# A recommendation tower with nine tables in SBUF in place of ten, on 128 partitions, and another order of unit 0 and of the last unit

## The edit

- Table 12 is gathered as a cold feature, so 9 features are looked up and 17 gathered. The hot tables are stacked and padded to 1024 rows on the host and lie on 128 partitions.
- There are three one-hot buffers; in unit 0 three one-hots are made ahead of three cuts, and ScalarE's parts of the tables come earlier.
- `keep_pace` has a mark for each Gram chunk and each lookup, two gathers to a mark; in unit 0, three to a lookup after the first seven.
- The zeros of `xT` are written by GpSimd in place of VectorE.
- At the end, the layers of units 6 and 7 are interleaved: the second layer of the last unit goes chunk by chunk into `l_ps` and `s_ps` as the first layer's chunks come out.

```diff
-HOT = (2, 3, 6, 8, 9, 12, 22, 23, 24, 25)
+HOT = (2, 3, 6, 8, 9, 22, 23, 24, 25)
-    ONEHOTS = 2
+    ONEHOTS = 3
...
-            if u == UNITS - 1 and i < M1:
+            if u < UNITS - 1:
+                return h_ps[:, 0:UNIT]
+            if i < M1:
                 return g_ps[i // 2][:, 4 * (i % 2):4 * (i % 2) + 2, :].rearrange("m a s -> m (a s)")
-            return h_ps[:, 0:UNIT]
+            return (l_ps, s_ps)[i - M1][:, 0, :]
...
-            for h, f in enumerate(HOT):
-                sp.dma_start(stage[:, h, :], tables[f].rearrange("(p k) d -> p (k d)", k=HOT_ROWS)
+            for h in range(NH):
+                sp.dma_start(stage[:, h, :], hot_tables[h].rearrange("(p k) d -> p (k d)", k=HOT_ROWS)
...
+            for a in range(2):
+                last = pool.memset(xT[:, a, :, FEATS:ROWS], 0.0)
+            last.then_inc(pads_zero, 1)
...
                     if m >= 7:
-                        pool.wait_ge(looked_up, 2 * (m - 7) // 5 + 1)
+                        pool.wait_ge(looked_up, (m - 7) // 3 + 1)
                 elif m % 2 == 0:
                     k = m // 2
-                    if k < 6:
-                        pool.wait_ge(gram_done, 2 * CHUNKS * (u - 1) + (1, 2, 3, 4, 6, 8)[k])
+                    if k < 2 * CHUNKS:
+                        pool.wait_ge(gram_done, 2 * CHUNKS * (u - 1) + k + 1)
                     else:
-                        pool.wait_ge(looked_up, NH * u + k - 5)
+                        pool.wait_ge(looked_up, NH * u + k - 2 * CHUNKS + 1)
...
+            def last_first_part(i):
+                for q in range(PQ):
+                    last = hidden_chunk(UNITS - 1, i, q, False, q == PQ - 1)
+                last.then_inc(h_done, 1)
+            def last_second_part(k):
+                pe.wait_ge(h_cut, M1 * (UNITS - 1) + k + 1)
+                for i in range(M2):
+                    last = second_chunk(UNITS - 1, i, k, k == 0, k == M1 - 1)
+                    if k == M1 - 1:
+                        last.then_inc(h_done, 1)
+            def last_layers():
+                layer(UNITS - 2, M1)
...
                 for i in range(M1):
-                    hidden_chunk(u, i, PQ, True, False)
+                    hidden_chunk(UNITS - 1, i, PQ, True, False)
                 turn_z(TILES - 1)
+                layer(UNITS - 2, M1 + 1)
                 pe.wait_ge(z_cut, TILES)
-                for i in range(M1):
-                    for q in range(PQ):
-                        last = hidden_chunk(u, i, q, False, q == PQ - 1)
-                    last.then_inc(h_done, 1)
+                last_first_part(0)
+                last_first_part(1)
+                last_second_part(0)
+                last_first_part(2)
+                last_second_part(1)
+                last_first_part(3)
+                last_second_part(2)
+                layer(UNITS - 2, M1 + M2)
+                last_second_part(3)
+                layer(UNITS - 1, M1 + M2)
...
             one_hot(0, 0)
+            one_hot(0, 1)
+            one_hot(0, 2)
             dve.memset(zc[:, PAIR_ROWS:], 0.0)
-            for a in range(2):
-                last = dve.memset(xT[:, a, :, FEATS:ROWS], 0.0)
-            last.then_inc(pads_zero, 1)
-            cut_table(0)
-            one_hot(0, 1)
-            cut_table(1)
+            for h in range(3):
+                cut_table(h)
...
+    laid["hot_tables"] = _np.stack([
+        _np.pad(laid[f"tbl_{f}"], ((0, P * HOT_ROWS - laid[f"tbl_{f}"].shape[0]), (0, 0))) for f in HOT])
```

More of the change, by code:

```diff
@@ L13 @@
 P = 128
-HOT = (2, 3, 6, 8, 9, 12, 22, 23, 24, 25)
-HOT_TABLE = 1000
+HOT = (2, 3, 6, 8, 9, 22, 23, 24, 25)
 HOT_ROWS = 8
-HOT_P = HOT_TABLE // HOT_ROWS
 NF = 26
@@ L49, in pair_rows, with dlrm_tower @@
     return out
-def dlrm_tower(nc, dense, ids, hot_ids, tables, w_pairs, w_dense, w_dense2, w2, small, y):
+def dlrm_tower(nc, dense, ids, hot_ids, hot_tables, tables, w_pairs, w_dense, w_dense2, w2, small, y):
     B, D = dense.shape
@@ L60, in dlrm_tower @@
     LAYERS = M1 + M2 + 1
-    HOT_PAIRS = NH // 2
+    PAIRS = (NH + 1) // 2
     assert D == P
@@ L107, in dlrm_tower @@
         ident16 = sb("ident16", [P, P], F16)
-        row_of = sb("row_of", [HOT_P, HOT_ROWS])
+        row_of = sb("row_of", [P, HOT_ROWS])
         emb = sb("emb", [P, 2, NC + 1, D])
         xT = sb("xT", [P, 2, P, ROWS])
-        with nc.sbuf_tensor("stage", [HOT_P, NH, HOT_ROWS * D], F32) as stage:
+        with nc.sbuf_tensor("stage", [P, NH, HOT_ROWS * D], F32) as stage:
             pass
-        hot_low = sb("hot_low", [HOT_P, NH, HOT_ROWS * D], F32R)
-        hot_high = sb("hot_high", [HOT_P, NH, HOT_ROWS * D], F32R)
+        hot_low = sb("hot_low", [P, NH, HOT_ROWS * D], F32R)
+        hot_high = sb("hot_high", [P, NH, HOT_ROWS * D], F32R)
         with nc.sbuf_tensor("ones", [P, P], F32) as ones:
             pass
-        onehot = [sb(f"onehot{i}", [HOT_P, HOT_ROWS, UNIT], F32R) for i in range(ONEHOTS)]
+        onehot = [sb(f"onehot{i}", [P, HOT_ROWS, UNIT], F32R) for i in range(ONEHOTS)]
         zg = [sb(f"zg{a}", [P, FEATS, ROWS]) for a in range(2)]
@@ L315, in spread_indices @@
             def spread_indices(u, c):
-                n = HOT_PAIRS * u + c
+                n = PAIRS * u + c
                 if n == 0:
@@ L321, in spread_indices @@
                 else:
-                    pe.wait_ge(onehot_ready, 2 * n)
-                for a in range(2):
+                    pe.wait_ge(onehot_ready, NH * u + 2 * c)
+                for a in range(min(2, NH - 2 * c)):
                     row = NH * u + 2 * c + a
@@ L331, in look_up @@
                 if h % 2 == 0 and (u or h):
-                    pe.wait_ge(hot_out, HOT_PAIRS * u + h // 2)
+                    pe.wait_ge(hot_out, PAIRS * u + h // 2)
                 if u == 0:
@@ L356, in gram @@
                 if c == 0:
-                    pe.wait_ge(hot_out, HOT_PAIRS * (t // 2 + 1))
+                    pe.wait_ge(hot_out, PAIRS * (t // 2 + 1))
                     pe.wait_ge(emptied, NUMBER["cold", t, RUNS - 1] + 1)
@@ L390, in hidden_chunk, with second_chunk @@
                                 z_high[0:rows, q, :], z_low[0:rows, q, :], start, stop)
+            def second_chunk(u, i, k, start, stop):
+                cols = slice(P * i, P * (i + 1))
+                return in_parts(hidden_place(u, M1 + i), w2_high[:, k, cols], w2_low[:, k, cols], h1_high[:, k, :],
+                                h1_low[:, k, :], start, stop)
             def layer(u, i):
-                out = hidden_place(u, i)
                 n = (LAYERS - 1) * u + i
@@ L402, in layer @@
                         pe.wait_ge(y_copied, u)
-                elif u < UNITS - 1 or i > M1:
+                else:
                     pe.wait_ge(h_ready, n)
@@ L410, in layer @@
                 elif i < M1 + M2:
-                    cols = slice(P * (i - M1), P * (i - M1 + 1))
                     pe.wait_ge(h_cut, M1 * (u + 1))
@@ L415, in layer @@
                     for k in range(M1):
-                        last = in_parts(out, w2_high[:, k, cols], w2_low[:, k, cols], h1_high[:, k, :],
-                                        h1_low[:, k, :], k == 0, k == M1 - 1)
+                        last = second_chunk(u, i - M1, k, k == 0, k == M1 - 1)
                     last.then_inc(h_done, 1)
@@ L421, in layer @@
                     pe.wait_ge(h_ready, (LAYERS - 1) * (u + 1))
+                    pe.wait_ge(y_copied, u)
                     for tile in range(2):
@@ L426, in layer @@
                     last.then_inc(y_done, 1)
-            def last_first_layer():
-                u = UNITS - 1
+            def last_first_part(i):
[10 more added lines that the diff above has]
+                layer(UNITS - 2, M1)
                 pe.wait_ge(out_act, CHUNKS * TILES)
@@ L450, in _ @@
                 look_up(u, 1)
+                turn(even, 1)
                 if u >= 2:
                     layer(u - 2, M1)
-                turn(even, 1)
                 look_up(u, 2)
@@ L478, in _ @@
                     spread_indices(u + 1, 0)
-                look_up(u, 9)
                 turn(odd, 0)
@@ L499, in _ @@
                 gram(odd, 3)
[L500 to L504, removed]
+            last_layers()
         @block.vector
@@ L510, in one_hot @@
                 if h % 2 == 0:
-                    dve.wait_ge(spread, HOT_PAIRS * u + h // 2 + 1)
+                    dve.wait_ge(spread, PAIRS * u + h // 2 + 1)
                 if n >= ONEHOTS:
                     dve.wait_ge(looked_up, n - ONEHOTS + 1)
-                here = s_ps[0:HOT_P, h % 2, :].unsqueeze(1).to_broadcast([HOT_P, HOT_ROWS, UNIT])
-                rows = row_of[:].unsqueeze(2).to_broadcast([HOT_P, HOT_ROWS, UNIT])
+                here = s_ps[0:P, h % 2, :].unsqueeze(1).to_broadcast([P, HOT_ROWS, UNIT])
+                rows = row_of[:].unsqueeze(2).to_broadcast([P, HOT_ROWS, UNIT])
```

(65 more changed lines are left out.)

## The program it belongs to

```python
e = jnp.stack([tbl_0[ids[:, 0]], tbl_1[ids[:, 1]], ..., tbl_25[ids[:, 25]]], axis=1)
combined = jnp.concatenate([dense_features[:, None, :], e], axis=1)
interactions = jnp.einsum('bfd,bgd->bfg', combined, combined)
z = jnp.concatenate([dense_features, interactions[:, iu0, iu1]], axis=1)
h = jnp.concatenate([z, dense_features], axis=1)
h = jnp.maximum(h @ W_top1 + b_top1, 0.0)     # 607 x 512
h = jnp.maximum(h @ W_top2 + b_top2, 0.0)     # 512 x 256
y = h @ W_top3                                # 256 x 1
```

## The kernel as it stood

| what | value |
|---|---|
| time, median of 3 | 434.68 us |
| profiled execution | 435.86 us, span 434.0 us |
| busy: PE, DVE, ACT, POOL | 397.1, 298.8, 190.1, 249.8 us |
| gathers (L299) | 256, mean 0.973 us; unpaced ones in unit 0 take 0.95 us and follow each other after 0.30 us; the two at 10.14 and 20.14 us, where VectorE cut a table (1.23 us), take 1.97 us |
| a gather from issue to landing | median 2.6 us (4.9 us in the first 60 us) |
| one-hots (L517) | 80, mean 2.286 us |
| table transfers | 10 of 500 KB; last landed at 52.0 us |
| last lookup of unit 0 | ends at 58.1 us |
| last Gram chunk of unit 0 | ends at 76.0 us |
| last Gram chunk of unit 7 | ends at 411.5 us |

### Its profile

One profiled execution on the slowest core, in us unless ns is written; L12 is line 12 of the kernel. 1 busy time (PEld: TensorE's weight loads), 2 busy tenths in 40 slices (PEclk: granted clock), 3 DMA queues, 4 the chain that ended last, 5 costly groups with the idle time before them and its releaser, 6 DMA issues.

```text
span 434.0 us, 8172 instructions
## 1 busy us (share of the span) xinstructions
PE 397.1 (91%) x3344; PEld 388.2 (89%) x3344; DVE 298.8 (69%) x290; ACT 190.1 (44%) x411; POOL 249.8 (58%) x263
## 2 busy tenths in 40 slices
PE   0677689889999999999999999999999999999975
PEld 0666589889999999999999999999999999999974
DVE  5776755998678756977588756877587847872631
ACT  2234336344643365424733365334634365345632
POOL 6576656666766565666766565666666665663000
PEclk9978889999999999999999999999999999999999
DMA  5344731112121121111111111211121111111000
GB/s 133 139 152 153 212 108 50 45 50 56 43 50 47 40 54 38 50 51 50 48 51 44 45 48 44 59 41 49 44 56 50 42 47 43 48 42 32 2 2 1
DMA packets 13616, 25.58 MB, mean 59 GB/s; under 512 B 4846, under 2 KB 7614, under 8 KB 13580
## 3 DMA queue, kind: packets, MB, share of 16 engines
q0 software_dynamic: 8192, 16.79, 15.4%
q1 hardware_dynamic: 5292, 8.27, 5.8%
q10 hardware_dynamic: 96, 0.00, 0.0%
HBM read 25.04 MB, written 0.01 MB: 58 GB/s over the span
## 4 chain that ended last, share of the span: by engine, by line
PE 83%; SPq 6%; DMA 6%; DVE 2%; ACT 1%; issue 1%; DVEq 0%
PE l_ps L339 31%; PE g_ps L369 25%; PE t_ps L351 6%; DMA stage<-in_tbl 6%; SPq L252 5%; PE h_ps L381 5%; PE h_ps L383 5%; PE h_ps L382 5%; PE s_ps L326 2%; PE h_ps L424 2%; PE t_ps L377 1%; DVE onehot L517 1%; PE g_ps L381 1%; DVE zf L541 0%; ACT h L721 0%
## 5 line engine op out<-in xcount | busy, mean ns | idle before, releaser
L299 POOL DMA_INDIRECT emb<-in_tbl,idx x256 | 249.0, 973 | 145.4 <-issue 55.9
L517 DVE TENSOR_TENSOR onehot<-s_ps,row_of 125x2048 fp32r<-125x2048 f32 x80 | 180.6, 2286 | 24.8 <-PE s_ps L326 21.9
L369 PE MATMUL g_ps<-xT 128*123 128x108 f32 x1024 | 116.3, 271 | 0.2 <-ACT xT L669 0.2
L369 PEld LDWEIGHTS g_ps<-xT 128*123 128x123 f32 x1024 | 113.5, 187 | 0.6 <-ACT xT L669 0.5
L339 PE MATMUL l_ps<-onehot,hot_low 125*128 125x256 f32 x640 | 97.9, 297 | 13.8 <-DVE hot_low L521 7.8
L339 PEld LDWEIGHTS l_ps<-onehot,hot_low 125*128 125x128 f32 x640 | 84.3, 196 | 16.9 <-DVE hot_low L521 7.8
L339 PE MATMUL l_ps<-onehot,hot_high 125*128 125x256 f32 x640 | 93.5, 291 | 0.0
L339 PEld LDWEIGHTS l_ps<-onehot,hot_high 125*128 125x128 f32 x640 | 86.3, 200 | 0.0
L690 ACT COPY zg<-g_ps 27x216 f32<-27x216 f32 x160 | 52.8, 330 | 46.4 <-PE g_ps L369 45.2
L669 ACT COPY xT<-l_ps 128x512 f32<-128x512 f32 x40 | 31.9, 797 | 92.2 <-PE l_ps L339 92.2
L534 DVE COPY zg<-g_ps 27x216 f32<-27x216 f32 x96 | 36.9, 384 | 40.8 <-PE g_ps L369 39.9
(11 more groups left out here) (49 smaller groups left out, 287.9 us busy)
## 6 DMA issues: line engine op xcount, KB each, us to landing
stage<-in_tbl SPq DMA_DIRECT2D x10, 500.0 KB
emb<-in_tbl,idx POOLq DMA_INDIRECT x256, 2.6
emb<-in_r_dense_features SPq DMA_DIRECT2D x16, 64.0 KB, 2.0
wz<-in_W_pairs SPq DMA_DIRECT2D x1, 512.0 KB
w2s<-in_W_top SPq DMA_DIRECT2D x1, 512.0 KB, 8.7
wz<-in_W_dense SPq DMA_DIRECT2D x1, 256.0 KB
wd<-in_W_dense SPq DMA_DIRECT2D x1, 256.0 KB
wz<-in_W_pairs SPq DMA_DIRECT2D x1, 216.0 KB
```

The lines of the kernel that those rows point to most:

```text
L299: pool.indirect_dma_start(emb[:, t % 2, place, :], None, tables[f][:, :], bass.IndirectOffsetOnAxis(ap=idx[:, t, f:f + 1], axis=0)).then_i ...
L369: last = pe.matmul(g_ps[c % 2][0:TALL, i, 0:WIDE], four.rearrange("d s f -> d (s f)")[:, 0:TALL], four[:, :, 0:FEATS], start=True, stop=True)
L517: dve.tensor_tensor(onehot[n % ONEHOTS][:], here, rows, ALU.is_equal).then_inc(onehot_ready, 1)
```

## On the chip

The kernel now needs 5.8% less time.

The changed kernel takes 410.67 us (median of 8 runs, 410.19 to 411.46); the kernel before, run beside it, 436.08 us (median of 8, 434.57 to 436.68). The ratio is 0.9425, 95% interval 0.941 to 0.944: 25.4 us less. The profiled execution took 410.24 us, with a span of 408.5 us.

What follows compares the result with a forecast made beforehand. TensorE was taken to bound the kernel from unit 1 on, with unit 0 waiting for the tables. 434.7 - 12.6 (units 1 to 7) - 11 (unit 0) - 3.8 (end) = 407.3 us; predicted 407 us, 400 to 414.

Steps and rivals of the forecast that it cites:

- 125 rows load slowly because they don't spread over the DMA engines: Unit 0's table load: 125 rows spread unevenly over the engines, about 150 GB/s; nine tables on 128 land by some 25 us.
- gathers then set unit 0: Unit 0 after the table load: seven gathers before the first lookup at about 15 us, 27 more at 1.25 us.
- The sum: Unit 0: gathers issued by 55 us, 2.6 us to land, 9 us of Grams: 67 us in place of 76.
- a unit loses 1.8 us: Units 1 to 7: one lookup (1.91 us) and spread (about 0.12) less, two 0.11 us transposes more; 12.6 us in all.
- TensorE alone bounds a unit: From unit 1 on: TensorE, busy for all of a 45 us middle window, bounds the kernel; a unit lasts 47.9 us.
- the end gives 3.8 us: After 411.5 us: TensorE stands through activations and cuts; the new order fills most of 4.8 us of gaps.
- added gathers would make GpSimd the limit of a unit (441 us): Units: gathers slowed by VectorE to 1.45 us each bound a unit at 49.3 us, seven add 10 us; slower 0.02.

## Review

### Why the prediction was right, and which step was off

The forecast was 407 us, 400 to 414, from 434.7 us before; 410.67 us was measured, 25.4 us under the 436.08 us of the kernel before in the same set.

**Main cause.** Two parts of about equal size make most of the gain. The first is the transfer of the tables to 128 partitions. The kernel before with that alone (ten tables, old order) took 424.4 us in place of 436.3, 11.9 us less; the changed kernel with its tables put back on 125 partitions took 422.3 us, 11.6 us more. The second is the tenth lookup that fell out of each unit: units 1 to 7 took 324.0 us in place of 335.6, and with the tables back on 125 partitions still 324.2. The new gathering marks and the third one-hot buffer came with it and were not taken apart from it. The new order of the last two units' layers, put alone into the kernel before, gave 4.0 us. Together these are 11.9 + 11.6 + 4.0 = 27.5 us, 2.1 us more than was measured. Of that, 1.4 us is that the full change ends unit 0 at 66.03 us, later than the new transfer alone (64.65 us); the rest was not traced.

**That 125 rows load slowly because they don't spread over the DMA engines: the number of rows is shown as the cause; the idle engines are read from the DMA share.** The prediction put the share at 0.4 to 0.5 with about 150 GB/s, against 0.9 with about 300 GB/s for weights on 128 partitions; the rows show 0.3 to 0.5. After the change the tables load at about 390 GB/s and are there by 19.5 us in place of 52.0 (25 was forecast). The kernel before with each transfer of 125 rows cut into 112 and 13 took 424.4 us, as much less as with 128 rows, at about 250 GB/s. The changed kernel with nine tables of 125 rows, stacked as in the changed kernel and in one transfer each, was back at about 150 GB/s, with the last table landed at 45.0 us. The Trainium skill, "DMA: Bandwidth & Descriptors", section "Why a DMA increments its semaphore by 16 and not by 1", says that the number of engines is the largest k up to 16 that divides the slowest dimension of both sides. By that rule 125 rows use 5 engines, 128 and 112 use 16, and 13 use 13; the three rates agree with its order. Which engines carried what was not read here.

**That gathers then set unit 0: right.** The sum gave unit 0's end at 67 us, 9 us earlier; 11 us was then taken, as a choice between 9 and 15. Measured: 66.03 us, 9.9 us earlier. The chain of waits runs over GpSimd's gathers from 17.0 to 49.3 us, one each 1.25 us but for five longer ones. Without their pace (no wait for lookups ahead of the gathers of unit 0) unit 0 ended at 62.4 us and the kernel took 406.2 us. Parts of the sum were off and nearly cancelled, which is luck: the first lookup ended at 16.8 us, not 15; five gathers were lengthened by a table cut, by 3.6 us together, not six by 1 us each (in the kernel before not only the two at 10.14 and 20.14 us but seven had been lengthened, by 0.5 to 1.0 us each); the last gather of unit 0 was issued by 54.0 us, not 55; and after the wait for rows one Gram chunk took 3.28 us in place of 1.71, at a granted clock of 0.53.

The lengthened gathers took 1.43 to 1.78 us where others took 0.94; each was issued while a cut of a table was running, and a cut reads both its inputs from SBUF. Gathers beside one-hots, which read one input from PSUM, stayed at 0.94 us, and so did three that were issued 0.6 to 0.7 us ahead of a cut (at 11.39, 18.29 and 23.85 us). The Trainium skill, "GPSIMD Engine Reference", section "Specifications", says that GpSimd's SBUF interface contends with VectorE instructions that have two SBUF inputs, and the trace agrees.

**The price of the other edits of unit 0.** The 128-row transfer alone, with ten tables, ended unit 0 at 64.65 us; the full change ended it at 66.03 us. One table less does not shorten unit 0 once the gathers set its length: it adds two of them, 2.5 us. The edits of unit 0 were not run one by one.

**That a unit loses 1.8 us: the work was right, the step that TensorE alone bounds a unit was not.** TensorE's work in units 1 to 7 fell by 13.0 us, where 12.6 us was forecast, but the units became only 11.6 us shorter. A middle unit fell from 48.00 to 46.77 us, 1.23 us in place of 1.8. The step that failed is the silent one that a lookup can be taken out without moving anything else. The removed lookup stood between the spread of the next unit's first indices and the next such spread; VectorE needs 4.50 us for the two one-hots between them, and with 1.91 us less work in between TensorE now stands 0.58 us in every middle unit. With the first spread moved ahead of the ninth lookup the wait was gone, a middle unit took 46.02 us, and the kernel 406.0 us. Unit 1 hid part of this in the total: TensorE's waits there fell from 3.0 to 1.6 us, and it became 47.55 - 44.59 = 2.96 us shorter. The 1.98 us between 48.00 and 46.02 is 0.18 us more than the rows of the prediction add up to; that was not traced.

**That the end gives 3.8 us: right.** The stretch behind the last Gram chunk fell from 22.46 to 18.48 us, by 4.0 us, and with the new order alone the kernel before took 4.0 us less. TensorE's waits in it, 1.4 + 1.3 + 1.2 + 1.1 = 5.0 us before (forecast: 4.8 us of gaps), are 0.6 + 0.6 + 0.3 = 1.5 us after.

**That added gathers would make GpSimd the limit of a unit (441 us): it did not come.** Gathers in the steady stretch stay at 0.94 us with 0.30 us between them, 42.5 us a unit against 46.8. The 441 us of this rival also left out what unit 0 gains by the tables; with the 11 us that the forecast took for it, it would have been about 430 us.

The forecast was 3.7 us below the measured time. Unit 0 gave 9.9 in place of 11 us, the units 11.6 in place of 12.6, the end 4.0 in place of 3.8: together 1.9 us. Another 1.4 us is that the kernel before took 436.08 us in the new set of runs and 434.68 us in the first, and 0.3 us is that 407.3 was rounded to 407.

### What to carry to other kernels

Look at the DMA share beside the GB/s while a load is waited for. Where the share is well under 1 with transfers queued (0.3 to 0.5 here), the number of rows of a transfer is the first thing to try, by padding (125 to 128 rows here) or by cutting it (112 and 13 rows here). When work is taken out of an engine that is busy all the time, list which other engines had that stretch to prepare something; the signal that starts them may have to move up by as much. When a transfer stops being the limit, price the next chain (here the gathers, at 1.25 us each) before you count the whole gain.

### What the runs showed of the hardware that was not expected

- Three rates for nearly the same bytes: about 150 GB/s in transfers of 125 rows, about 250 in pairs of 112 and 13, about 390 in transfers of 128. That the pair stays well under 128 rows at a DMA share of 0.9 was not expected, and its cause stays open.
- With 125 rows SyncE's queue was itself held up: its issues of a table took up to 5.6 us each in the kernel before (median 3.07 us). With 128 rows they took 0.36 to 0.68 us, and as pairs of 112 and 13 rows 0.32 to 0.48 us.
- A gather issued while a table cut ran took up to 0.84 us longer in the changed kernel; one that was issued 0.6 to 0.7 us ahead of the cut did not.
- Behind two stands of TensorE in unit 0 (1.84 and 2.49 us) the clock was 0.53 from 50 to 55 us and a Gram chunk took 3.28 in place of 1.71 us; TensorE had been busy for 2.62 of the 5 us before. In the run with ten tables on 128 partitions it had been busy for 4.75 us of them, and the clock stayed at 1.00, while TensorE was busy for 2.41 us from 50 to 55 us.
